# A unit's 24 narrow gate matmuls dealt out between its wide matmuls on TensorE

## The chip, the cores and the metric

The kernel runs on all eight cores of one Trainium2 chip. Each core works on its own tokens and reads what it needs of the rest; nothing is exchanged between cores. The metric is the device time of the slowest core in microseconds, as the median of several runs. The profile is one profiled execution of the slowest core (core 6 here).

## The reference

A pre-norm block over x of shape (2, 4096, 256): local attention, then a feed-forward part with product keys ("PEER"). What matters here is the second part, for each token and each of 8 heads:

```python
sim = einsum('pbnhd,hkpd->pbnhk', q, keys_p)          # 2 halves x 64 keys
scores, idx = top_k(sim, 8)
all_scores = scores[0][..., :, None] + scores[1][..., None, :]
sc, pk = top_k(all_scores.reshape(..., 64), 8)        # 8 experts of 4096
hmid = einsum('bnd,bnhkd->bnhk', inputs, down[indices])
hmid = sigmoid(sc) * gelu(hmid)
out = einsum('bnhk,bnhkd->bnd', hmid, up[indices])
```

## The kernel before

The kernel does not gather the rows of `down` and `up`. It computes the hidden value of every one of the 4096 experts for every token, multiplies it by a dense matrix of gates that is zero where an expert was not chosen, and multiplies the product by `up`. A core has 1024 tokens, in GROUPS = 4 groups of 256. A group's work is cut into ST = 16 steps, called units here, and each unit has three kinds of matmul on TensorE:

- `hidden(d)` (line 836): 12 wide matmuls, 256 moving columns in float32r, 256 experts times 256 tokens. They write `ps_hid` (two banks), and ScalarE turns it into the grid with a GELU (line 982).
- `gates(q)` (line 849): 24 narrow matmuls, 64 moving columns in bfloat16, three for each of 8 tokens, which multiply one-hot rows (`rows_hot`) by one-hot columns times gate values (`cols_gate`, in three bfloat16 parts). They write `ps_gate` (two banks). VectorE multiplies the grid by the result (`weigh`, line 1348).
- `add_up(r, s)` (line 818): 12 wide matmuls that add 256 experts' outputs to `ps_y`. They need the weighed grid split into a rounded part (`wgt_hi`, ScalarE, line 1002) and a rest (`wgt_lo`, GpSimd, line 613; in the last group VectorE).

The groups overlap. The loop `experts` runs r from -2 to 4 and s from 0 to 15; at (r, s) TensorE does `hidden` for group r+2, the gates of group r+1 and the adding up of group r. So the stages differ in what a unit holds:

- stage -2: only `hidden` (9 units), and the choice of the first group's experts.
- stage -1: 12 wide of `hidden` (none in the first unit) and 24 narrow.
- stages 0 and 1: 12 wide of `hidden`, 24 narrow, and 12 wide of `add_up` (none in the first unit).
- stage 2: 24 narrow and 12 wide of `add_up`; in the first unit the 12 wide are the last `hidden`.
- stage 3: 12 wide of `add_up`.

At s = 0 and s = 8 of the stages up to 1 `choice_scores` (line 788) stands ahead of the unit, 8 fp32 records of 512 columns; three transposes (line 801) close some units, and four (line 698) stand in the thirteenth.

The order on TensorE is written out by hand and waits stand in it as semaphore counts. Ahead of its first matmul `gates(q)` waits for `hits_ready` and `first_ready` (VectorE), `cols_ready` (GpSimd) and `gated` (VectorE has weighed two units back). VectorE makes the one-hots of unit q+1 once `gate_done` says that unit q-1 is through, since the one-hot buffers are two; then it weighs unit q-1, multiplies the first two gate parts of unit q+1 (line 1328), and does one slice of the next choice of experts (lines 1244 to 1301).

Of the kernel before, what the change touches and what calls it, by code (L numbers as in the profile page):

```python
# [19 lines left out]
def window_attention_peer_kernel(  # L20
# [29 lines left out]
    HC = H // P  # L50
# [20 lines left out]
    HK = NK // 2  # L71
    ST = 16
    CS, PS = CH // ST, P // ST
# [3 lines left out]
    with ctx:  # L77
        def sb(name, shape, dt=f32):
            return ctx.enter_context(nc.sbuf_tensor(name, shape, dt))

        def sem(name):
            return ctx.enter_context(nc.semaphore(name))
# [64 lines left out]
        rows_hot = [sb(f"rows_hot{i}", [P, P, PS], bf16) for i in range(2)]  # L147
        cols_hot = [sb(f"cols_hot{i}", [P, 2 * HK, PS], bf16) for i in range(2)]
        cols_gate = [sb(f"cols_gate{i}", [P, 3, 2 * HK, PS], bf16) for i in range(2)]
# [79 lines left out]
        ps_gate = [bank[5], bank[6]]  # L229
# [94 lines left out]
        hits_ready = sem("hits_ready")  # L324
        first_ready = sem("first_ready")
        cols_ready = sem("cols_ready")
        gate_done = sem("gate_done")
        gated = sem("gated")
        hid_done = sem("hid_done")
# [4 lines left out]
        y_done = sem("y_done")  # L334
# [10 lines left out]
        def is_group(g):  # L345
            return 0 <= g < GROUPS

        def wait(eng, s, value):

            if value > 0:  # L350
                eng.wait_ge(s, value)
# [20 lines left out]
        def hidden_at(r, s_):  # L372

            if r == -2:
                left = ST - AHEAD
                return [AHEAD + k for k in range(left) if (ST * (k + 1) - 1) // left == s_]
            d = ST * (r + 2) + s_ - 1
            return [d] if ST <= d < ST * GROUPS else []
# [11 lines left out]
        SPLIT_AT = (TS + 5, 5)  # L390
        TANH_AT = 7
        DVE_PARTS = 2
        POOL_FROM, FLOAT_AT = 2, 6
        LAST_GATES = ST * (GROUPS - 1)

# [121 lines left out]
        def _(pool):  # L517
# [99 lines left out]
            def gate_rows(q, n, s_):  # L617
# [5 lines left out]
                wait(pool, gate_done, q - 1)  # L623
                m = DVE_PARTS
                shape = [P, 3 - m, 2 * HK, PS]
# [18 lines left out]
        def _(pe):  # L644
            mm = nc.tensor.matmul
# [43 lines left out]
            def group_input(g):  # L689

                if g > 0:
                    wait(pe, ct_read, 2 * g - 1)
                wait(pe, bt_read, g)
                wait(pe, bt_split, g)
                wait(pe, lnb_in[g % 2], 16 * (g // 2 + 1))
                for c in range(HC):
                    for u in range(2):
                        last = nc.tensor.transpose(ps_bt[:, c, u * P:(u + 1) * P], lnb[g % 2][:, u, c * P:(c + 1) * P], ident[:, :])  # L698
                last.then_inc(bt_done, 1)
# [80 lines left out]
            def choice_scores(n):  # L780

                wait(pe, bt_read, n // 2 + 1)
                wait(pe, topi_ready, UNITS * n)
                if n == 0:
                    pe.wait_ge(fold_copied, 4)
                for m in range(2):
                    for c in range(HC):
                        last = mm(ps_sim[m][:, :], lnbT[:, c, n % 2 * P:(n % 2 + 1) * P], fold[:, c, m * 512:(m + 1) * 512],  # L788
                                  start=(c == 0), stop=(c == HC - 1))
                    last.then_inc(sim_done, 1)  # L790

            def turn_codes(n):

                wait(pe, codes_ready, n + 1)
                wait(pe, tanh_ready, n + 1)
                g = min((n + 1) // 2 + 1, GROUPS)
                wait(pe, bt_read, g)
                wait(pe, bt_split, g)
                wait(pe, ct_read, n)
                for a_ in range(3):  # L800
                    last = nc.tensor.transpose(ps_ct[:, a_, :], codes[:, a_, :, :].rearrange("p d s -> p (d s)"), ident[:, :])  # L801
                last.then_inc(ct_done, 1)

            def add_up(r, s_):

                if r == GROUPS - 1:
                    wait(pe, last_split, s_ + 1)
                else:
                    wait(pe, wgt_split, ST * r + s_ + 1)
                wait(pe, up_in[s_ % 4], 16 * (4 * r + s_ // 4 + 1))  # L810
                if s_ == 0:
                    wait(pe, y_added, r)
                hi_p = up_hi[:, CS * H * s_:CS * H * (s_ + 1)].rearrange("p (c d) -> p c d", c=CS)
                lo_p = up_lo[s_ % 4][:, :].rearrange("p (c d) -> p c d", c=CS)
                terms = [(u, w[:, c, u * P:(u + 1) * P], t_[:, c, :]) for c in range(CS) for u in range(2)
                         for w, t_ in ((wgt_hi[s_ % 2], hi_p), (wgt_hi[s_ % 2], lo_p), (wgt_lo[s_ % 2], hi_p))]
                for m, (u, w, t_) in enumerate(terms):
                    last = mm(ps_y[:, u, :], w, t_, start=(s_ == 0 and m == 0),  # L818
                              stop=(s_ == ST - 1 and m == len(terms) - 1))
                last.then_inc(y_done, 1)  # L820

            def hidden(d):

                g, s_ = d // ST, d % ST
                if d == 0:
                    pe.wait_ge(table_rounded, ST)
                if s_ == 0:
                    wait(pe, bt_split, g + 1)
                wait(pe, down_in[s_ % 4], 16 * (d // 4 + 1))
                wait(pe, gel_ready, d - 1)  # L830
                for c in range(CS):
                    hi, lo = down_hi5[:, s_, :, c, :], down_lo4[s_ % 4][:, :, c, :]
                    terms = [(w[:, k, :], x_[g % 2][:, k, :]) for k in range(HC)
                             for w, x_ in ((hi, ln_hi), (hi, ln_lo), (lo, ln_hi))]
                    for m, (w, x_) in enumerate(terms):
                        last = mm(ps_hid[s_ % 2][:, c * GT:(c + 1) * GT], w, x_,  # L836
                                  start=(m == 0), stop=(m == len(terms) - 1))
                last.then_inc(hid_done, 1)

            def gates(q):  # L840

                s_ = q % ST
                wait(pe, hits_ready, q + 1)
                wait(pe, first_ready, q + 1)
                wait(pe, cols_ready, min(q + 1, LAST_GATES))
                wait(pe, gated, q - 1)
                for j in range(PS):
                    for m in range(3):
                        last = mm(ps_gate[s_ % 2][:, j * 2 * HK:(j + 1) * 2 * HK], rows_hot[s_ % 2][:, :, j],  # L849
                                  cols_gate[s_ % 2][:, m, :, j], start=(m == 0), stop=(m == 2))  # L850
                last.then_inc(gate_done, 1)

            def experts(half, par):
                r = 2 * half + par
                for s_ in range(ST):
                    u = s_ // TS
                    if is_group(r + 2) and s_ % TS == 0:
                        choice_scores(2 * (r + 2) + u)
                    if s_ == 0 and is_group(r - 1):
                        add_up(r - 1, ST - 1)  # L860
                    if is_group(r + 3) and s_ == INPUT_AT:
                        group_input(r + 3)
                    for d in hidden_at(r, s_):
                        hidden(d)
                    if is_group(r + 1):
                        gates(ST * (r + 1) + s_)
                    if s_ > 0 and is_group(r):
                        add_up(r, s_ - 1)
                    if is_group(r + 1) and s_ == CODES_AT[1]:
                        turn_codes(2 * (r + 1) + 1)  # L870
                    if is_group(r + 2) and s_ == CODES_AT[0]:
                        turn_codes(2 * (r + 2))
                    if r == GROUPS:
                        break
            most_sums()
            for d in range(BEFORE_SUMS):
                hidden(d)
            last_two_sums()
            for d in range(BEFORE_SUMS, AHEAD):
                hidden(d)  # L880
            rounds(-2, GROUPS, experts)


# [156 lines left out]
        def _(dve):  # L1040
# [279 lines left out]
            def first_parts(q, n, s_):  # L1320
# [4 lines left out]
                wait(dve, hits_ready, q + 1)  # L1325
                m = DVE_PARTS if q < LAST_GATES else 3
                shape = [P, m, 2 * HK, PS]
# [122 lines left out]
```

## Time and profile before

| | |
|---|---|
| runs (3) | median 782.01 us, 781.84 to 783.1 |
| profiled execution, slowest core (6) | span 781.2 us, some 0.8 us under the median of the runs |
| spans of the eight cores | 776.0 to 781.2 us |
| mean granted TensorE clock by core | 0.855 to 0.879 |
| TensorE busy | 693.7 us (89%), 4728 matmuls |
| VectorE busy | 598.3 us (77%) |
| GpSimd, ScalarE busy | 317.5 us (41%), 290.8 us (37%) |
| narrow gate matmuls | 1536 |
| wide matmuls of `hidden` and `add_up` | 768 and 768 |
| chain that ended last | PE 57%: L849 24%, L818 16%, L836 12% |

A matmul stands in the trace as two records, the weight load (PEld) and the matmul (PE). They are pipelined: a record is longer than the distance to the next one, so distances between starts or between ends give the rate, and not the length of a record. The granted clock is 1.00 at 2.4 GHz and 0.50 at 1.2 GHz.

### The profile page before, as it was taken

What the parts mean: (1) busy time and instruction counts of PE and PEld (TensorE: products, weight loads), DVE (VectorE), ACT (ScalarE), POOL (GpSimd) and SP (SyncE); (2) the same over time, 40 slices, a digit from 0 to 9 for tenths busy, and PEclk for the clock granted to TensorE, in tenths of its full rate; (3) what the DMA queues carried; (4) which work ended last, traced back from release to release, by engine and by line L of the source; (5) the groups of instructions that cost most, each with busy time, mean ns of one, the idle gap of its engine ahead of it and who ended that gap; (6) DMA issues with size and microseconds to landing.
All of it is one profiled execution on the core that took longest, in us unless ns stands there. A gap on an engine that the chain in (4) does not pass through costs nothing.

```text
span 781.2 us, 13851 instructions; the slowest of 8 cores (776.0 to 781.2 us)
## 1 busy us (share of the span) xinstructions
PE 693.7 (89%) x4728; PEld 648.2 (83%) x4728; DVE 598.3 (77%) x1920; ACT 290.8 (37%) x718; POOL 317.5 (41%) x276
## 2 busy tenths in 40 slices
PE   3897797877777867969999999999999999999998
PEld 2786786776667757758989899899899899999997
DVE  3699999999999997699878777476467566755533
ACT  2586676666766742451102222132122122111122
POOL 4034655646646451463232433525343444332200
PEclk9899999899998996986978888898888898777789
DMA  6057523233222201553212222222122221112134
GB/s 149 9 153 216 171 88 111 81 107 108 84 70 80 68 1 42 159 177 97 59 52 81 68 95 72 77 83 82 68 81 82 68 82 55 55 55 68 55 110 120
DMA packets 46677, 69.07 MB, mean 88 GB/s; under 512 B 5264, under 2 KB 21648, under 8 KB 46608
## 3 DMA queue, kind: packets, MB, share of 16 engines
q1 hardware_dynamic: 46608, 68.20, 29.1%
q8 instruction: 38, 0.62, 0.3%
q14 instruction: 31, 0.25, 0.1%
HBM read 56.64 MB, written 11.53 MB: 87 GB/s over the span
## 4 chain that ended last, share of the span: by engine, by line
PE 57%; DVE 4%; issue 0%; ACT 0%; POOL 0%; DVEq 0%; POOLq 0%
PE bank L849 24%; PE bank L818 16%; PE bank L836 12%; PE bank L788 3%; PE bank L762 1%; DVE topi L1250 1%; PE bank L801 1%; DVE besti L1272 0%; DVE hot L1288 0%; DVE pos L1275 0%; DVE best L1267 0%; PE bank L698 0%; DVE pair L1265 0%; DVE rows_hot L1317 0%; POOL cols_gate L626 0%
## 5 line engine op out<-in xcount | busy, mean ns | idle before, releaser
L849 PE MATMUL bank<-cols_gate,rows_hot 128*128 128x64 bf16 x1536 | 199.3, 303 | 3.5 <-POOL cols_gate L626 3.5
L849 PEld LDWEIGHTS bank<-cols_gate,rows_hot 128*128 128x128 bf16 x1536 | 182.8, 147 | 7.8 <-issue 4.3
L613 POOL TENSOR_TENSOR wgt_lo<-grid,wgt_hi 128x512 fp32r<-128x512 f32 x48 | 72.0, 1501 | 181.8 <-ACT wgt_hi L1002 179.7
L1317 DVE TENSOR_TENSOR rows_hot<-iota_rows,codesT 128x1024 bf16<-128x1024 bf16 x64 | 49.0, 766 | 114.4 <-PE bank L849 109.8
L1002 ACT ACTIVATE wgt_hi<-grid 128x512 fp32r<-128x512 f32 x64 | 40.5, 633 | 192.3 <-PE bank L818 175.8
L713 PE MATMUL bank<-ln_hi,wgt_lo 128*128 128x256 f32 x272 | 64.8, 321 | 45.0 <-DVE ln_lo L1153 45.0
L713 PEld LDWEIGHTS bank<-ln_hi,wgt_lo 128*128 128x128 f32 x272 | 50.0, 214 | 56.8 <-DVE ln_lo L1153 56.8
L818 PE MATMUL bank<-up_hi,wgt_hi 128*128 128x256 f32 x256 | 90.4, 353 | 1.0 <-DVE xres L1307 0.9
L982 ACT ACTIVATE grid<-bank 128x512 f32<-128x512 f32 x64 | 38.5, 601 | 134.8 <-PE bank L836 128.2
L836 PE MATMUL bank<-ln_hi,down_hi 128*128 128x256 f32 x256 | 87.4, 342 | 1.2 <-DMA down_lo<-down_lo_scratch 1.2
L818 PE MATMUL bank<-up_hi,wgt_lo 128*128 128x256 f32 x256 | 86.0, 336 | 0.0
L569 POOL TENSOR_TENSOR hot<-hot,flat 128x512 f32<-128x512 f32 x31 | 39.7, 1279 | 112.6 <-DVE flat L1143 112.6
L818 PE MATMUL bank<-up_lo,wgt_hi 128*128 128x256 f32 x256 | 85.3, 333 | 0.0
L836 PE MATMUL bank<-ln_lo,down_hi 128*128 128x256 f32 x256 | 82.0, 320 | 0.0
L836 PE MATMUL bank<-ln_hi,down_lo 128*128 128x256 f32 x256 | 81.2, 317 | 0.0
L626 POOL TENSOR_TENSOR cols_gate<-cols_hot,gate 128x512 bf16<-128x512 bf16 x48 | 52.5, 1093 | 61.3 <-DVE cols_hot L1317 61.3
L1348 DVE TENSOR_TENSOR grid<-grid,bank 128x512 f32<-128x512 f32 x64 | 68.8, 1076 | 5.3 <-PE bank L849 5.3
L818 PEld LDWEIGHTS bank<-up_hi,wgt_hi 128*128 128x128 f32 x256 | 61.2, 239 | 2.9 <-DVE wgt_lo L1337 2.7
L836 PEld LDWEIGHTS bank<-ln_hi,down_hi 128*128 128x128 f32 x256 | 60.1, 235 | 3.6 <-DMA down_lo<-down_lo_scratch 2.4
L818 PEld LDWEIGHTS bank<-up_hi,wgt_lo 128*128 128x128 f32 x256 | 62.4, 244 | 0.0
L818 PEld LDWEIGHTS bank<-up_lo,wgt_hi 128*128 128x128 f32 x256 | 61.9, 242 | 0.2 <-issue 0.2
L836 PEld LDWEIGHTS bank<-ln_lo,down_hi 128*128 128x128 f32 x256 | 59.8, 233 | 1.2 <-issue 1.2
(146 smaller groups left out, 1572.9 us busy)
## 6 DMA issues: line engine op xcount, KB each, us to landing
down_lo<-down_lo_scratch SPq DMA_DIRECT2D x64, 256.0 KB, 2.9
up_lo<-up_lo_scratch SPq DMA_DIRECT2D x64, 256.0 KB, 2.7
flat<-x_tiles SPq DMA_DIRECT2D x34, 256.0 KB, 3.1
grid<-down_t SPq DMA_DIRECT2D x16, 256.0 KB, 4.0
down_lo_scratch<-down_lo SPq DMA_DIRECT2D x16, 256.0 KB, 3.8
grid<-up_c SPq DMA_DIRECT2D x16, 256.0 KB, 4.3
up_lo_scratch<-up_lo SPq DMA_DIRECT2D x16, 256.0 KB, 3.0
flat<-w_query SPq DMA_DIRECT2D x4, 512.0 KB, 9.4
```

The costliest lines, as they stand in the source:

```text
L569: g.tensor_tensor(acc_mid[:, 0, :], acc_mid[:, 0, :], l2, ALU.add).then_inc(stats_added, 1)
L613: g.tensor_tensor(wgt_lo[s_ % 2][:, :, :].rearrange(tokens, b=ST), grid[d // ST % 2][:, :, s_, :, :].rearrange("p b c t -> p c b t"), wgt_ ...
L626: g.tensor_tensor(cols_gate[s_ % 2][:, m:3, :, :], cols_hot[s_ % 2][:, :, :].unsqueeze(1).broadcast_to(shape), gate3[u][:, m:3, j:j + PS]. ...
L713: last = mm(ps_g[:, m, :], w, x_, start=(t_ == 0), stop=(t_ == len(terms) - 1))
L788: last = mm(ps_sim[m][:, :], lnbT[:, c, n % 2 * P:(n % 2 + 1) * P], fold[:, c, m * 512:(m + 1) * 512], start=(c == 0), stop=(c == HC - 1))
L818: last = mm(ps_y[:, u, :], w, t_, start=(s_ == 0 and m == 0), stop=(s_ == ST - 1 and m == len(terms) - 1))
L836: last = mm(ps_hid[s_ % 2][:, c * GT:(c + 1) * GT], w, x_, start=(m == 0), stop=(m == len(terms) - 1))
L849: last = mm(ps_gate[s_ % 2][:, j * 2 * HK:(j + 1) * 2 * HK], rows_hot[s_ % 2][:, :, j], cols_gate[s_ % 2][:, m, :, j], start=(m == 0), sto ...
L982: a(grid[d // ST % 2][:, :, d % ST, :, :].rearrange("p b c t -> p c b t"), ps_hid[d % 2][:, :].rearrange("p (c b t) -> p c b t", c=CS, b=S ...
L1002: a(wgt_hi[s_ % 2][:, :, :].rearrange(tokens, b=ST), grid[r % 2][:, :, s_, :, :].rearrange("p b c t -> p c b t"), ACT.Copy).then_inc(wgt_r ...
L1317: last = v.tensor_tensor(hits[s_ % 2][:, :, :], iota[:, :, :], codesT[u][:, a_, j:j + PS].unsqueeze(1).broadcast_to(iota.shape), ALU.is_equal)
L1348: v.tensor_tensor(block_, block_, ps_gate[b % 2][:, :].rearrange("p (t s c) -> p t s c", s=ST, c=CS), ALU.mult).then_inc(gated, 1)
```

## The change

The 24 narrow matmuls of a unit no longer stand in one run between `hidden` and `add_up`. `hidden` and `add_up` get three arguments (the unit `q` whose gates are to be dealt out, a position, and how many per wide matmul), and after each wide matmul they call `gates` for the next one or two. `per` is 1 where the unit has 24 wide matmuls and 2 where it has 12; a unit without any keeps its run. The four waits of `gates` stand ahead of its first narrow matmul, now behind the unit's first wide one; `gate_done` is raised by the last. `hid_done` and `y_done` are raised by the last wide matmul as before. The matmuls, their operands and their number stay the same.

```diff
+        PARTS = 3
-            def add_up(r, s_):
+            def add_up(r, s_, q=None, at=0, per=0):
...
-                last.then_inc(y_done, 1)
+                    if m == len(terms) - 1:
+                        last.then_inc(y_done, 1)
+                    gates(q, at + m * per, at + (m + 1) * per)
...
-            def hidden(d):
+            def hidden(d, q=None, at=0, per=0):
...
-                last.then_inc(hid_done, 1)
+                        k = c * len(terms) + m
+                        if k == CS * len(terms) - 1:
+                            last.then_inc(hid_done, 1)
+                        gates(q, at + k * per, at + (k + 1) * per)
...
-            def gates(q):
-
+            def gates(q, first, end):
+
+                if q is None or first >= min(end, PS * PARTS):
+                    return
                 s_ = q % ST
-                wait(pe, hits_ready, q + 1)
-                wait(pe, first_ready, q + 1)
-                wait(pe, cols_ready, min(q + 1, LAST_GATES))
-                wait(pe, gated, q - 1)
-                for j in range(PS):
-                    for m in range(3):
-                        last = mm(ps_gate[s_ % 2][:, j * 2 * HK:(j + 1) * 2 * HK], rows_hot[s_ % 2][:, :, j],
-                                  cols_gate[s_ % 2][:, m, :, j], start=(m == 0), stop=(m == 2))
-                last.then_inc(gate_done, 1)
+                if first == 0:
+                    wait(pe, hits_ready, q + 1)
+                    wait(pe, first_ready, q + 1)
+                    wait(pe, cols_ready, min(q + 1, LAST_GATES))
+                    wait(pe, gated, q - 1)
+                for k in range(first, min(end, PS * PARTS)):
+                    j, m = divmod(k, PARTS)
+                    last = mm(ps_gate[s_ % 2][:, j * 2 * HK:(j + 1) * 2 * HK], rows_hot[s_ % 2][:, :, j],
+                              cols_gate[s_ % 2][:, m, :, j], start=(m == 0), stop=(m == PARTS - 1))
+                    if k == PS * PARTS - 1:
+                        last.then_inc(gate_done, 1)
...
-                    for d in hidden_at(r, s_):
-                        hidden(d)
-                    if is_group(r + 1):
-                        gates(ST * (r + 1) + s_)
-                    if s_ > 0 and is_group(r):
-                        add_up(r, s_ - 1)
+                    units, adds = hidden_at(r, s_), s_ > 0 and is_group(r)
+                    q = ST * (r + 1) + s_ if is_group(r + 1) else None
+                    both = 3 * HC * CS * (len(units) + adds)
+                    per = -(-PS * PARTS // both) if both and q is not None else 0
+                    at = 0
+                    for d in units:
+                        hidden(d, q, at, per)
+                        at += 3 * HC * CS * per
+                    if adds:
+                        add_up(r, s_ - 1, q, at, per)
+                        at += 3 * HC * CS * per
+                    if q is not None:
+                        gates(q, at, PS * PARTS)
```

## Rows read from the trace of the kernel before

**Rows 1.** The page, its first line.
```profile
span 781.2 us, 13851 instructions; the slowest of 8 cores (776.0 to 781.2 us)
```
**Rows 2.** Stages -1 (in halves), 0 and 1, 2: busy time, granted clock.
```profile
core 6: us, PE busy (x) PEld busy (x) DVE busy (x) ACT busy (x) POOL busy (x), PEclk, DMA share, GB/s
353.40:398.30 44.90, 44.85 (x299) 41.48 (x299) 40.22 (x118) 5.61 (x15) 14.08 (x14) 0.77 0.22 62
398.30:442.80 44.50, 44.50 (x306) 41.99 (x304) 35.19 (x113) 8.33 (x20) 12.21 (x13) 0.81 0.24 72
442.80:670.00 227.20, 227.20 (x1579) 218.60 (x1578) 147.32 (x451) 46.19 (x99) 97.20 (x84) 0.85 0.24 75
670.00:750.00 80.00, 80.00 (x568) 78.98 (x568) 44.92 (x62) 11.04 (x22) 22.65 (x19) 0.74 0.20 57
```
**Rows 3.** Chain in stage -1: start us, us, what.
```profile
383.21 1.43 PE bank L836 x12
...
389.01 2.95 PE bank L849 x24
391.96 5.11 PE bank L788 x8
...
417.87 0.44 PE bank L698 x4
...
422.70 2.66 PE bank L836 x12
...
438.09 3.44 PE bank L788 x8
```
**Rows 4.** Waits of VectorE from 398 to 750 us: total us, times, longest.
```profile
DVE rows_hot L1317 <- PE bank L849: 107.7, 47, 7.1
```
**Rows 5.** Timeline of PE at clock 1.00: start, us, instruction (narrow windows).
```profile
511.04 0.28 PE L836 MATMUL bank<-ln_hi,down_lo 128*128 128x256 f32 x1
511.16 0.32 PE L849 MATMUL bank<-cols_gate,rows_hot 128*128 128x64 bf16 x1
...
511.16 0.45 PE L849 MATMUL bank<-cols_gate,rows_hot 128*128 128x64 bf16 x2
...
513.61 0.66 PE L849 MATMUL bank<-cols_gate,rows_hot 128*128 128x64 bf16 x4
514.02 0.37 PE L818 MATMUL bank<-up_hi,wgt_hi 128*128 128x256 f32 x1
```
**Rows 6.** Timeline of PEld at clock 1.00, the same place.
```profile
510.92 0.19 PEld L836 LDWEIGHTS bank<-ln_hi,down_lo 128*128 128x128 f32 x1
511.16 0.14 PEld L849 LDWEIGHTS bank<-cols_gate,rows_hot 128*128 128x128 bf16 x1
```
**Rows 7.** Timeline of PE at clock 0.50, stage 2.
```profile
713.53 0.41 PE L818 MATMUL bank<-up_hi,wgt_lo 128*128 128x256 f32 x1
713.75 0.33 PE L849 MATMUL bank<-cols_gate,rows_hot 128*128 128x64 bf16 x1
...
713.75 0.46 PE L849 MATMUL bank<-cols_gate,rows_hot 128*128 128x64 bf16 x2
...
716.21 0.66 PE L849 MATMUL bank<-cols_gate,rows_hot 128*128 128x64 bf16 x4
716.63 0.56 PE L818 MATMUL bank<-up_hi,wgt_hi 128*128 128x256 f32 x1
```
**Rows 8.** Timeline of PEld at clock 0.50, the same place.
```profile
713.74 0.30 PEld L849 LDWEIGHTS bank<-cols_gate,rows_hot 128*128 128x128 bf16 x3
```
**Rows 9.** Timeline of VectorE, one unit's fixed part, stage -1.
```profile
412.05 0.69 DVE L1317 TENSOR_TENSOR rows_hot<-iota_rows,codesT 128x1024 bf16<-128x1024 bf16 x1 [1.36 <-PE bank L849]
...
412.99 1.06 DVE L1348 TENSOR_TENSOR grid<-grid,bank 128x512 f32<-128x512 f32 x1
413.97 0.77 DVE L1328 TENSOR_TENSOR cols_gate<-cols_hot,gate 128x1024 bf16<-128x1024 bf16 x1
```
**Rows 10.** Chain at the start of stage 3.
```profile
747.70 4.03 PE bank L818 x24
...
751.75 0.70 DVE xres L1307
```

## The prediction

> **What bounds the kernel now.** I read the spans of the cores first, then the page, the stages, the chain of waits, and last single records at the borders between narrow and wide matmuls. The slowest core spans 781.2 us [rows 1]. In stages 0, 1 and 2 TensorE has a matmul in flight all the time: 227.20 busy in 227.20 us, 80.00 in 80.00, and stage -1 is as full (44.85 of 44.90, 44.50 of 44.50) [rows 2]. VectorE, next in line, waited 107.7 us for the gate matmuls from 398 to 750 us [rows 4]. So what the change does to TensorE's rate is what it does to the time. From 353 to 750 us that is 396.6 us.
>
> Two things set the rate. One is the clock. Twelve wide matmuls take 1.43 us where it is full and up to 2.66 us where it is low, but a run of 24 narrow ones takes 2.95 us in both cases [rows 3]: 0.12 us each, so the low level costs the wide ones alone. The mean granted clock is 0.85 in stages 0 and 1, where a unit has 24 wide and 24 narrow, and 0.74 to 0.81 where it has 12 wide [rows 2]. A change that mixes them could keep the clock up. The other is what a border between the kinds costs, and the change takes a unit from two or so of these borders to 24 or 48.
>
> **A border, at the full clock.** The last wide matmul starts at 511.04 and ends at 511.32, the first narrow one ends at 511.48: 0.16 us from end to end; the next narrow one ends at 511.61, 0.13 later. At the other border the last narrow one ends at 514.27 and the first wide one at 514.39: 0.12 [rows 5]. So wide, narrow, wide takes 0.28 us, against 0.24 for one of each inside runs (1.43/12 and 2.95/24 [rows 3]). Wide, narrow, narrow, wide takes 0.41 by ends; I take 0.40, as the two ends are each rounded, against 0.36. Where the 0.04 comes from shows in the weight loads: the one for the last wide matmul stands at 510.92, 0.12 ahead of its matmul, but the first narrow one's stands at 511.16, when the wide matmul ahead (511.04) has been streaming for 0.12 us [rows 5, 6]. It was not loaded under it. At the low clock it is the same with larger numbers: that load stands at 713.74, 0.21 behind the wide matmul's start at 713.53 [rows 7, 8].
>
> The Trainium skill ("TensorE: Matmul & The Clock Gate", section "Part 2: What happens when you issue a matmul") has the next weights loaded while this tile's matmul runs. By that rule the border costs nothing and one pair takes 0.24 us; in these records it is so within a run and at narrow to wide, but not at wide to narrow.
>
> **A border, at the low clock.** Wide to narrow: ends 713.94 and 714.08, 0.14. Narrow to narrow: 714.21, 0.13. Narrow to wide: 716.87 and 717.19, 0.32 [rows 7]. So a pair takes 0.46 us and a wide one with two narrow ones 0.59 by ends; I take 0.57 (again for the rounding). A unit of 12 wide then takes 6.8 us at the low clock and 4.8 at the full one; a unit of 24 pairs 11.0 and 6.7.
>
> **Which level holds.** Today the clock falls about a narrow run and comes back within the wide run behind it; no row shows what an even mix does. I bound it by both levels. At the full level the mix keeps wide work coming every 0.28 or 0.40 us, far denser than a run of 24 narrow ones, so I let the full level hold once it is there. At the low level the mix has no dense wide stretch left that lifts it, so I let it stay low until something dense comes: the scores (L788, 8 records, 3.44 us at the full clock, 5.11 when entered low [rows 3]).
>
> **The sum.**
> - Stage -1, units 0 to 7 (44.9 us now [rows 2]). Unit 0 has no wide matmul and stays a bare run, 2.95 us, behind which the clock is low. Seven units at 6.8 are 47.6, the transposes 0.6, the scores 5.1: 56.2, so +11.3.
> - Stage -1, units 8 to 15 (44.5 now): full behind the scores. Eight at 4.8 are 38.4, transposes 0.8 (0.44 for four [rows 3]), scores 3.4: 42.6, so -1.9. At the low level 61, +16.5.
> - Stages 0 and 1 (227.2 now): 30 units of 24 pairs at 0.28 are 201.6 and two of 4.8 are 9.6. Three scores take 10.3, sixteen transposes 1.7, the two 12-matmul runs that stay at the border of a stage 2.9: 226.1, so -1.1. By the bounds of a pair (0.24 as in runs, 0.29 if the late load pushes the next one too) it is -30 to +6.
> - Stage 2 (80.0 now): 16 at 4.8 and 0.3 for transposes are 77.1, so -2.9; at the low level 109, +29.
> - Start of stage 3: the last gates now end with `add_up` of unit 14, not before it. Behind them come VectorE's weighing (1.06 us [rows 9]), ScalarE's rounding and a subtraction of the same 128x512, an estimate of 0.6 to 1.1 each; TensorE is covered by 12 wide ones (1.43) and the 0.70 us of line 1307 with its waits that is there anyway [rows 10]. I add 0.5.
>
> Together +5.9 on 781.2: 787.1. The median lies 0.8 over the span, so 788 us.
>
> **What is hidden.** `gate_done` comes up to a unit's half later and the gates' waits stand earlier, so VectorE has one unit from `gate_done` of q-1 to the first narrow of q+1 where it had nearly two. Its fixed part runs from 412.05 to 414.74, 2.7 us [rows 9], against 4.8 us for the shortest full unit; with its slice of the choice it has 40.22 us of work in the eight units of 44.9 and 35.19 in the next [rows 2], 5.0 and 4.4 each. That is close to 4.8: in stage -1 a full-clock unit can't become faster than about 5. If it did fall behind, the narrow matmul and all wide ones behind it would wait. In stages 0 to 2 VectorE has 147 of 227 us and 45 of 80. GpSimd's and ScalarE's parts are further off. SP's loads of the low table parts wait on `hid_done` and `y_done` for a piece three units back: covered.
>
> **Rivals.**
> - Border free and clock full: pairs at 0.24 and wide ones with two narrow at 0.36 give 198 us in stages 0 and 1 (-29) and 70 in stage 2 (-10). In stage -1 the low mix then takes 0.22 + 0.24 a wide one, 5.5 a unit, and its first half 47.2 (+2); the second is held by VectorE at some 4.7 a unit (-3). With the 0.5, that is -39.5: 743 us. For it: within runs the loads hide [rows 3]. Against it: the late loads [rows 6, 8]. Chance 0.17. This is what the Trainium skill's rule quoted above would bring.
> - The mix of two narrow to one wide does not hold the full level: +16.5 in place of -1.9, +29 in place of -2.9: 838 us; if it falls part of the way, between 800 and 838. For it: these stages have the lowest clock now. It decides wherever one low stretch starts, since nothing in stage 2 lifts it. Chance 0.28.
> - Pairs fall too: 30 units at up to 11.0 us in place of 6.7, up to +129. For it: nothing but that the level is unseen. Chance 0.07.
> - VectorE's late one-hots stall TensorE in stage -1: 0.2 us a unit, 2 to 3 us over the stage: 791 us. For it: 5.0 us of work a unit in the first half; against it: there the low clock gives 6.8. Chance 0.05.
>
> **How the numbers follow.** The forecast has 0.43: 788, by itself 765 (pair at 0.25) to 798 (0.29 and a slower VectorE). What this kernel's measurement can tell from no change is about 0.2%, 1.6 us. The forecast's own spread puts 0.13 of its chance under that, 0.09 within it and 0.21 over it. Faster: 0.17 + 0.13 = 0.30. Same: 0.09. Slower: 0.28 + 0.07 + 0.05 + 0.21 = 0.61. The range goes down to 757 (a free border with part of the clock) and up to 838 (second rival whole).
>
> **What would show it.** Weight loads of narrow matmuls that stand about 0.12 us behind each wide one's start, and pairs at 0.28; a flat clock of 0.50 from unit 1 to unit 7 of stage -1 with units of 6.8 us; 1.00 through stages 0, 1, with units of 6.7 us; stage 2 either flat at 1.00 or flat at 0.50. I am wrong if pairs take 0.24, if the low mix lifts itself, or if the clock swings inside the mix.

## The result, and the profile after

The changed kernel is slower: ratio 1.049 to the kernel before, 95% interval 1.042 to 1.056, medians 824.66 us and 782.56 us. The forecast was 788 us with a range of 757 to 838. The direction held, but the size was missed, +42 us against +6. That the range holds the time is luck: its upper end was the price of the second rival (stage 2 and half of stage -1 at the low clock), which did not come; what came instead lies in stages 0 and 1. (Ratios leave disturbed runs out; one of the four of this kernel, 848.5 us, was one.)

The page of the profile after, its first line:

```profile
span 822.9 us, 13851 instructions; the slowest of 8 cores (808.6 to 822.9 us)
```

The stages tell more. Core 5 (the slowest), the same four stretches as [rows 2], cut at the same matmuls, and the rest to the end; the clock is the third number from the right:

```profile
354.30:410.70 56.40, 55.95 (x289) 45.14 (x290) 38.24 (x118) 5.58 (x15) 13.64 (x14) 0.52 0.18 51
410.70:452.80 42.10, 42.10 (x305) 36.16 (x304) 34.74 (x112) 7.81 (x19) 11.50 (x12) 1.00 0.27 76
452.80:714.10 261.30, 260.97 (x1579) 219.48 (x1578) 160.11 (x450) 46.25 (x99) 91.35 (x83) 0.84 0.22 65
714.10:789.50 75.40, 75.40 (x580) 67.92 (x579) 59.14 (x65) 11.63 (x23) 23.93 (x19) 1.00 0.22 63
789.50:822.90 33.40, 27.95 (x206) 26.15 (x205) 13.36 (x19) 10.02 (x16) 0.00 (x0) 0.95 0.47 126
```

| stretch | before | forecast | after, core 5 |
|---|---|---|---|
| stage -1, units 0 to 7 | 44.9 | 56.2 | 56.4 |
| stage -1, units 8 to 15 | 44.5 | 42.6 | 42.1 |
| stages 0 and 1 | 227.2 | 226.1 | 261.3 |
| stage 2 | 80.0 | 77.1 | 75.4 |
| the rest to the end | 31.2 | 31.7 | 33.4 |

Four of the five came out within 2 us. Everything that was missed lies in stages 0 and 1: 35 us. The same stretch on core 2, whose whole span is 808.6 us, took less, and the spans fall in two sets:

```profile
450.70:701.00 250.30, 249.21 (x1579) 210.51 (x1577) 162.18 (x450) 46.13 (x99) 91.90 (x83) 0.93 0.22 67
```

```profile
core 0: 821.4 us, clock 0.874
core 1: 822.2 us, clock 0.872
core 2: 808.6 us, clock 0.901
core 3: 809.5 us, clock 0.901
core 4: 821.1 us, clock 0.872
core 5: 822.9 us, clock 0.870
core 6: 809.4 us, clock 0.903
core 7: 808.6 us, clock 0.899
```

So there are three causes to find: what a pair costs, why the clock of core 2 is 0.93 and not 1.00, and what cores 0, 1, 4 and 5 have that the others lack.

**The border.** Core 5 in stage 0 at clock 1.00, first the matmuls, then the weight loads (start, us, instruction):

```profile
480.22 0.32 PE L858 MATMUL bank<-cols_gate,rows_hot 128*128 128x64 bf16 x1
480.31 0.36 PE L839 MATMUL bank<-ln_hi,down_lo 128*128 128x256 f32 x1
480.52 0.31 PE L858 MATMUL bank<-cols_gate,rows_hot 128*128 128x64 bf16 x1
480.60 0.36 PE L839 MATMUL bank<-ln_hi,down_hi 128*128 128x256 f32 x1
```

```profile
480.22 0.14 PEld L858 LDWEIGHTS bank<-cols_gate,rows_hot 128*128 128x128 bf16 x1
480.22 0.25 PEld L839 LDWEIGHTS bank<-ln_hi,down_lo 128*128 128x128 f32 x1
480.51 0.14 PEld L858 LDWEIGHTS bank<-cols_gate,rows_hot 128*128 128x128 bf16 x1
480.52 0.25 PEld L839 LDWEIGHTS bank<-ln_hi,down_hi 128*128 128x128 f32 x1
```

From one wide record to the next is 0.29 us, for one wide and one narrow matmul, called a pair here. The narrow weight load (480.51) stands 0.20 behind the wide matmul's record (480.31), and the wide one's load right behind it: both wait for the matmul ahead. In [rows 5, 6] only the first narrow one of a run had this. Whole units of 24 pairs take 7.05 us, 0.294 a pair, the very top of the bound (0.29) and not the 0.28 that was used.

**The low level.** In units 1 to 7 of stage -1 the same core repeats a wide one with two narrow ones every 0.56 to 0.57 us, 6.80 us a unit, at clock 0.50 from end to end:

```profile
389.79 0.45 PE L858 MATMUL bank<-cols_gate,rows_hot 128*128 128x64 bf16 x2
389.99 0.56 PE L839 MATMUL bank<-ln_hi,down_lo 128*128 128x256 f32 x1
390.35 0.45 PE L858 MATMUL bank<-cols_gate,rows_hot 128*128 128x64 bf16 x2
390.56 0.56 PE L839 MATMUL bank<-ln_hi,down_hi 128*128 128x256 f32 x1
```

**The stretch that fell.** On core 2 units 28, 29 and 30 (stage 0) take 8.3, 10.3 and 11.2 us. The clock falls in the second and is 0.50 in the third, and it stays there up to the scores behind unit 31:

```profile
537.60:545.90 8.30, 7.21 (x51) 6.15 (x50) 6.10 (x25) 3.25 (x6) 3.35 (x6) 1.00 0.26 69
545.90:556.20 10.30, 10.30 (x49) 8.33 (x50) 5.23 (x14) 0.86 (x2) 2.47 (x2) 0.58 0.13 49
556.20:567.40 11.20, 11.20 (x50) 8.95 (x50) 5.59 (x23) 1.43 (x4) 2.31 (x2) 0.50 0.16 47
```

What stands ahead of it is the only wait of TensorE in these stages, for GpSimd. It stands at this place on all eight cores, and all eight fall to 0.50 behind it. Its length is 1.1 us on the four cores at 1.00, and 0.3 to 0.4 us on the other four, which were at 0.81 by then. Core 2, then core 5 (total us, times, longest):

```profile
PE bank L858 <- POOL cols_gate L627: 1.1, 1, 1.1
...
PE bank L858 <- POOL cols_gate L627: 0.3, 1, 0.3
```

ScalarE and GpSimd of core 2 there:

```profile
537.64 0.60 ACT L974 ACTIVATE ln_hi<-bank 128x512 fp32r<-128x512 f32 x1 [3.54 <-PE bank L699]
540.44 1.02 ACT L987 ACTIVATE lnbT<-bank,bs 128x256 f32<-128x256 f32 x2 [2.20 <-DVE ln_lo L1235]
541.35 0.63 ACT L1019 ACTIVATE wgt_hi<-grid 128x512 fp32r<-128x512 f32 x1
```

```profile
542.05 1.28 POOL L614 TENSOR_TENSOR wgt_lo<-grid,wgt_hi 128x512 fp32r<-128x512 f32 x1 [7.47 <-ACT wgt_hi L1019]
...
544.60 1.04 POOL L627 TENSOR_TENSOR cols_gate<-cols_hot,gate 128x512 bf16<-128x512 bf16 x1
```

Read from the end: GpSimd makes unit 29's `cols_gate` only at 544.60, since `wgt_lo` stands ahead of it in its queue; that waited for `wgt_hi`, and that stood on ScalarE behind the next group's input, where ScalarE waited 2.20 us for VectorE's `ln_lo`. In the kernel before, ScalarE waited for the same value 0.80 us in this unit:

```profile
523.83 0.60 ACT L957 ACTIVATE ln_hi<-bank 128x512 fp32r<-128x512 f32 x1 [4.20 <-PE bank L698]
525.23 1.02 ACT L970 ACTIVATE lnbT<-bank,bs 128x256 f32<-128x256 f32 x2 [0.80 <-DVE ln_lo L1218]
```

VectorE makes `ln_lo` 2.5 us after it starts on a unit in both kernels (521.98 to 524.51 before, 537.20 to 539.71 after), and it starts when `gate_done` comes. Before, that was 1.2 us ahead of the transposes that ScalarE waits for (523.20). Now `gate_done` comes at the end of the unit and VectorE starts 0.2 us behind them (536.99). TensorE, for its part, now needs `cols_gate` behind the first wide matmul of unit 29, where it had all 12 of `hidden` to do before.

**The third level.** On core 5 the clock is 0.81 from unit 24 to 28 and from unit 32 to 41, where a unit takes 7.76 us. One such unit:

```profile
595.50:603.30 7.80, 7.80 (x51) 6.75 (x50) 4.59 (x9) 1.66 (x4) 2.75 (x2) 0.81 0.21 47
```

The 35 us of core 5 then are: 720 pairs at 0.294 in place of 0.28, 10; units 28 to 31 at 47.9 us in place of 33.1 (three at 7.05 and one of 11.9 with the scores), 15; the rest, some 10, the 0.81 level (0.7 us a unit). Core 2 has the first two: the forecast's 226.1, 9.9 and 14 are 250.0 against 250.3 read.

### The profile page after: what moved, and what is told of

It reads as the page before. It is cut to its first block, busy times and chain, and to the rows that moved or that the text cites. A ratio compares the mean times of both kernels' runs of the same rounds, so it can differ in the third digit from the quotient of the medians.

```text
span 822.9 us, 13851 instructions; the slowest of 8 cores (808.6 to 822.9 us)
## 1 busy us (share of the span) xinstructions
PE 734.9 (89%) x4728; PEld 639.7 (78%) x4728; DVE 625.4 (76%) x1920; ACT 291.4 (35%) x718; POOL 312.4 (38%) x276
## 4 chain that ended last, share of the span: by engine, by line
PE 57%; DVE 5%; issue 1%; POOL 1%; ACT 0%; DVEq 0%; POOLq 0%
PE bank L858 26%; PE bank L839 14%; PE bank L819 13%; PE bank L789 3%; PE bank L763 1%; DVE topi L1267 1%; DVE hot L1297 1%; PE bank L802 0%; DVE besti L1289 0%; DVE hot L1305 0%; POOL cols_gate L627 0%; DVE rows_hot L1334 0%; DVE pos L1291 0%; DVE best L1284 0%; DVE pair L1282 0%
## 5 line engine op out<-in xcount | busy, mean ns | idle before, releaser
L858 PE MATMUL bank<-cols_gate,rows_hot 128*128 128x64 bf16 x1536 | 386.7, 313 | 5.0 <-POOL cols_gate L627 5.0
L858 PEld LDWEIGHTS bank<-cols_gate,rows_hot 128*128 128x128 bf16 x1536 | 191.6, 152 | 60.8 <-issue 7.7
L614 POOL TENSOR_TENSOR wgt_lo<-grid,wgt_hi 128x512 fp32r<-128x512 f32 x48 | 66.1, 1377 | 202.8 <-ACT wgt_hi L1019 202.8
L839 PE MATMUL bank<-ln_hi,down_hi 128*128 128x256 f32 x256 | 101.6, 397 | 2.1 <-DMA down_lo<-down_lo_scratch 2.1
L839 PE MATMUL bank<-ln_hi,down_lo 128*128 128x256 f32 x256 | 99.5, 389 | 0.0
L839 PE MATMUL bank<-ln_lo,down_hi 128*128 128x256 f32 x256 | 99.4, 388 | 0.0
L819 PE MATMUL bank<-up_lo,wgt_hi 128*128 128x256 f32 x256 | 92.1, 360 | 0.0
L819 PE MATMUL bank<-up_hi,wgt_lo 128*128 128x256 f32 x256 | 91.9, 359 | 0.0
L1334 DVE TENSOR_TENSOR cols_hot<-iota_cols,codesT 128x512 bf16<-128x512 bf16 x64 | 66.0, 1031 | 0.0
L839 PEld LDWEIGHTS bank<-ln_hi,down_lo 128*128 128x128 f32 x256 | 64.6, 252 | 0.0
```

What stands on the lines that cost most here:

```text
L614: g.tensor_tensor(wgt_lo[s_ % 2][:, :, :].rearrange(tokens, b=ST), grid[d // ST % 2][:, :, s_, :, :].rearrange("p b c t -> p c b t"), wgt_ ...
L839: last = mm(ps_hid[s_ % 2][:, c * GT:(c + 1) * GT], w, x_, start=(m == 0), stop=(m == len(terms) - 1))
L1334: last = v.tensor_tensor(hits[s_ % 2][:, :, :], iota[:, :, :], codesT[u][:, a_, j:j + PS].unsqueeze(1).broadcast_to(iota.shape), ALU.is_equal)
```

## The experiments

**e1: the wait taken away.** ScalarE rounds the weighed grid first and then does the next group's input.

```diff
-                    if is_group(r + 3) and s_ == INPUT_AT:
-                        group_high(r + 3)
-                        group_scaled(r + 3)
                     if is_group(r):
...
                           grid[r % 2]..., ACT.Copy).then_inc(wgt_rounded, 1)
+                    if is_group(r + 3) and s_ == INPUT_AT:
+                        group_high(r + 3)
+                        group_scaled(r + 3)
```

> The changed kernel, with one order changed on ScalarE: in the thirteenth unit of stage 0 the rounding of the weighed grid (wgt_hi) stands ahead of the two passes for the next group's input (ln_hi, lnbT), not behind them. Theory A: the low clock in units 28 to 31 of the changed kernel was set off by one wait: TensorE's first narrow matmul of unit 29 waited some 1.1 us for GpSimd's cols_gate, which stood behind wgt_lo, which waited for the late wgt_hi; the mix then never lifts the clock again until the scores. Without that wait units 28 to 30 take 7.05 us each at clock 1.00 in place of 8.3, 10.3 and 11.2, and unit 31 12 in place of 17.6: some 14 us less, 794 us on cores that show no level of 0.81. Theory B: the mix of narrow and wide itself lets the clock fall now and then (as a current limit would), and the wait is beside the point: a low stretch stays somewhere in stages 0 and 1, and the time stays at 809 to 825 us.

Ratio 1.028 (1.022 to 1.034), median 808.68 us. Core 2 spans 794.1 us, and its stages 0 and 1, and units 28 to 30 in them, hold the full clock:

```profile
450.60:686.60 236.00, 236.00 (x1579) 202.22 (x1577) 162.06 (x450) 46.26 (x99) 92.92 (x83) 1.00 0.24 71
537.60:558.70 21.10, 21.10 (x145) 18.33 (x145) 17.01 (x59) 4.81 (x10) 8.49 (x9) 1.00 0.24 76
```

14.3 us less than the 250.3 above: theory A. The 236.0 is also the forecast's 226.1 with 720 pairs at 0.294 (9.9). One wait of 1.1 us had cost 14, since the mix did not bring the clock back. On no core does TensorE wait in stages 0 to 2 of e1, and none falls to 0.50 there. Cores 4 and 5 (803.2 and 806.3 us) show the 0.81 level from stage -1 to unit 23, so theory B has a part that this run does not remove: 12 us between cores.

**e2 and e3: the parts.** e2 leaves stages 0 and 1 in runs; e3 also units 0 to 7 of stage -1. `step` 0 is the old order.

```diff
+                    step = 0 if r in (0, 1) else 1                                  # e2
+                    step = 0 if r in (0, 1) or (r == -1 and s_ < TS) else 1         # e3
...
+                    if not step and q is not None:
+                        gates(q, 0, PS * PARTS)
```

> The changed kernel, but stages 0 and 1 (24 wide and 24 narrow a unit) keep the old order: hidden, one run of 24 narrow, add_up. Stages -1 and 2 are dealt out, two narrow behind each wide. By the terms read so far: first half of stage -1 +11.5 (seven units of 6.80 us at clock 0.50), second half -2.4, stages 0 and 1 nothing, stage 2 -4.6, start of stage 3 +0.5 to +1: 787 us, 0.6% over the kernel before. Rival: the low clock of the first half has no other cause than the bare run of unit 0, so another phase of it may let the mix start full and the time fall to 777.

Ratio 1.010 (1.0025 to 1.0175), median 794.39 us on a chip where the kernel before had 785.45. The rival did not come: the first half of stage -1 starts low again and takes as long as in the changed kernel. Core 2 of e2, stage -1 in halves, stages 0 and 1:

```profile
351.40:408.30 56.90, 56.47 (x289) 45.28 (x289) 38.19 (x118) 5.57 (x15) 13.63 (x14) 0.52 0.17 53
408.30:451.70 43.40, 43.40 (x316) 37.55 (x314) 35.50 (x113) 8.42 (x20) 11.83 (x13) 1.00 0.23 73
451.70:672.50 220.80, 220.80 (x1567) 213.52 (x1565) 144.46 (x450) 45.92 (x99) 92.02 (x83) 0.88 0.24 76
```

> As the one before, and units 0 to 7 of stage -1 keep the old order too; only units 8 to 15 of stage -1 and all of stage 2 are dealt out. If the mix pays only where the clock is full when it starts and costs only where it is low: -2.4 and -4.6 with +0.5, 775.5 us, ratio 0.992. If the gains of those stages are given back later (VectorE or the end), 782 us, ratio 1.000.

Ratio 0.995 (0.991 to 0.999), median 781.4 us; 0.992 was expected and lies inside. The gain of the stages that start full is small, and by its interval only just clear of nothing; on core 0 the second half of stage -1 takes 43.5 us and stage 2 75.4, both at 1.00, against 44.5 and 80.0 before. On cores 4 to 7 of e3 (775.3 to 779.7 us against 767.5 to 772.0) the 0.81 level stood again in the stretches that would have been at 1.00.

**e4: both kinds of one type.** This is e1 with one more edit: the wide matmuls read the upper halves of their words as bfloat16, so products of `hidden` and `add_up` are coarser. Sizes, order and waits are those of e1.

```diff
+            def half(ap):
+                return ap.bitcast(bf16)[:, 1:2 * ap.shape[1]:2]
-                    last = mm(ps_y[:, u, :], w, t_, ...
+                    last = mm(ps_y[:, u, :], half(w), half(t_), ...
-                        last = mm(ps_hid[...], w, x_,
+                        last = mm(ps_hid[...], half(w), half(x_),
```

> The kernel of the first run of this call, with the wide matmuls of hidden and add_up fed with the upper halves of their float32r words read as bfloat16 (so its products are coarser): the same sizes, order and waits, but both kinds of matmul now have one type. Theory A: the narrow weight load is late because it follows a float32r matmul of another type: then it stands some 0.00 to 0.02 us behind the wide one's start in place of 0.20, and a pair takes 0.24 to 0.25 us in place of 0.295 at the full clock. Theory B: it is late behind any wide matmul (what counts is 256 columns in the array ahead of it, or the order): then it stays 0.20 behind, and the pair at 0.295.

735.36 us (a single run), against 808.68 for e1 with float32r. Core 1, matmuls and weight loads:

```profile
453.95 0.28 PE L861 MATMUL bank<-cols_gate,rows_hot 128*128 128x64 bf16 x1
454.04 0.30 PE L842 MATMUL bank<-ln_hi,down_lo 128*128 128x256 bf16 x1
454.18 0.28 PE L861 MATMUL bank<-cols_gate,rows_hot 128*128 128x64 bf16 x1
454.28 0.30 PE L842 MATMUL bank<-ln_hi,down_hi 128*128 128x256 bf16 x1
```

```profile
454.04 0.14 PEld L861 LDWEIGHTS bank<-cols_gate,rows_hot 128*128 128x128 bf16 x1
454.19 0.10 PEld L842 LDWEIGHTS bank<-ln_hi,down_hi 128*128 128x128 bf16 x1
```

The narrow load stands with the wide matmul (454.04), and a pair takes 0.237 us (0.23 and 0.24 here). Theory A: what makes the load late is the change from float32r to bfloat16, not the 256 columns. Nor does this mix keep the low level: units 1 and 2 of stage -1 stand at 0.50 (the second takes 5.15 us), unit 3 has 0.90 on average, and from unit 4 on it is 1.00 with 4.3 us. At the starts of stages 0 and 2 the clock dips behind a wait of 0.8 and of 0.3 us (units 17 and 49) and comes back within two units.

**e5 to e9: fewer borders.** The narrow matmuls stand behind every `step` wide ones, `step * per` at a time. All have e1's order on ScalarE; all but e5 have units 0 to 7 of stage -1 in runs.

```diff
-                    gates(q, at + m * per, at + (m + 1) * per)
+                    if step and (m + 1) % step == 0:
+                        gates(q, at + (m + 1 - step) * per, at + (m + 1) * per)
...
+                    step = 6 if both > 12 else 1          # e5, e6: 6 and 6 where a unit has 24 wide
+                    step = 12 if both > 12 else 1         # e7: 12 and 12
+                    step = 6 if both > 12 else 3          # e8: and 3 wide, 6 narrow where it has 12
+                    step = 12 if both > 12 else 3         # e9
```

> The kernel with ScalarE's new order, and in the units of 24 wide matmuls six narrow ones stand behind each six wide ones (4 borders each way in place of 24). If a border pair costs 0.053 us (0.295 against 0.242 in runs) wherever it stands, such a unit takes 5.8 + 4 x 0.053 = 6.0 us at clock 1.00 in place of 7.05; 30 units give 31 us, 763 us on cores without the 0.81 level, if six narrow in a row (0.73 us) don't let the clock fall. If the gain of the full clock needs the one-by-one order, the clock swings again as in the kernel before and a unit takes 6.6.

> As the one before, and units 0 to 7 of stage -1 in the old order. It should take another 11 us off: 752 us without the 0.81 level, ratio to the kernel before some 0.965. Rival: the fuller clock of stages 0 and 1 brings the 0.81 level on more cores, whose wide matmuls then cost 0.131 in place of 0.119 us, and the slowest core gives back up to 9 us.

> As e6_best, but in the units of 24 wide ones twelve narrow stand behind hidden and twelve behind add_up (2 borders each way). If only borders count, a unit takes 5.9 us and the time is 3 us under e6_best. If twelve narrow in a row (1.45 us) are enough to let the clock fall in some units, those take up to 7.3 and the time is over e6_best.

> As e6_best, but where a unit has 12 wide matmuls (second half of stage -1, stage 2) six narrow stand behind each three wide ones, in place of two behind each one. By the border's price a unit takes 4.37 + 4 x 0.05 = 4.55 in place of 4.73 us at the full clock, over 24 units 4 us less. If the coarser mix lets the clock fall in one of these stretches it stays low and costs up to 2.1 us a unit, up to 50 us.

> The two best sizes together: twelve narrow behind twelve wide in the units of 24 wide ones, six narrow behind three wide in the second half of stage -1 and in stage 2, the old order in the first half of stage -1. A unit of 24 wide takes 5.85 us in place of 5.91 of the run before (30 units, 2 us): ratio 0.950 to the kernel before.

| kernel | median us | ratio, interval |
|---|---|---|
| e5 | 774.62 | 0.982 (0.975 to 0.990) |
| e6 | 754.05 | 0.963 (0.958 to 0.968) |
| e7 | 750.23 | 0.958 (0.954 to 0.962) |
| e8 | 746.2 | 0.953 (0.948 to 0.958) |
| e9 | 745.53 | 0.951 (0.948 to 0.955) |

The kernels before of these runs had 783.49 and 784.3 us. Stages 0 and 1 in e6 (core 4) and e7 (core 0), to be held against 227.2 at 0.85 before and 236.0 at 1.00 in e1:

```profile
435.70:637.40 201.70, 201.70 (x1578) 189.56 (x1576) 162.79 (x450) 46.22 (x99) 94.03 (x83) 1.00 0.27 85
```

```profile
436.70:636.60 199.90, 199.90 (x1579) 190.45 (x1578) 150.23 (x449) 46.38 (x99) 92.96 (x83) 1.00 0.27 85
```

On all eight profiled cores of e6, e7, e8 and e9 the clock is 1.00 from unit 9 to the last unit with gates. The one-by-one order was not needed for it: with as many wide ones between, it also held with twelve narrow ones in a row. A unit takes 5.90 us with six and six and 5.84 with twelve and twelve, against 5.81 for a run of 24 at the full clock: three more border pairs cost 0.09, 0.03 each, while 24 alone-standing ones cost (7.05 - 5.81) / 23 = 0.054 each. e5 against e1 is the comparison with this edit alone: 0.982 against 1.028. e8 shows the same where a unit has 12 wide ones (core 2, second half of stage -1, then stage 2), 4.48 us a unit in place of 4.73, and no fall of the clock:

```profile
391.30:431.50 40.20, 40.20 (x306) 36.83 (x304) 35.60 (x114) 7.70 (x19) 12.06 (x13) 1.00 0.25 79
...
632.70:704.50 71.80, 71.80 (x579) 68.93 (x577) 60.59 (x65) 11.63 (x23) 23.61 (x20) 1.00 0.21 63
```

The rival of e8 (a fall worth up to 50 us) did not come. e9 against e8 is within both intervals. e5 missed its 763 us in the median. On its profile cores 0 to 3 (770.2 to 772.5 us, clock 0.880 to 0.893) stood over cores 4 to 7 (758.9 to 761.3), with 0.81 from unit 24 to 47; two of its five runs, with no core over 764.1 us, took 765.6 and 766.3.

**e10: does the mix keep the level it meets?**

```diff
-                    step = 0 if r == -1 and s_ < TS else 12 if both > 12 else 3
+                    step = 0 if r == -1 and s_ < 3 else 12 if both > 12 else 3
```

> As e9, but the mix of stage -1 begins at unit 3 and not at unit 8. It asks whether the mix keeps the level it meets. If so, a core whose clock is 1.00 at unit 3 has 1.00 and 4.5 us in units 3 to 7 (2 to 3 us less than e9), and one whose clock is 0.50 there has 0.50 and some 6.3 us in all five (6 us more); the slowest core is of the second kind if there is one. If the mix has a level of its own, all cores show the same clock in these units, whatever they had at unit 3.

Ratio 0.958 (0.954 to 0.962), median 749.27 us. Units 3 to 7, from 369 to 388 us, on a core of either kind, core 0 and then core 4:

```profile
369.00:388.00 19.00, 19.00 (x117) 17.77 (x116) 14.43 (x66) 1.80 (x3) 3.54 (x5) 0.50 0.15 42
...
369.00:388.00 19.00, 19.00 (x154) 18.28 (x153) 18.22 (x81) 2.60 (x5) 5.46 (x8) 1.00 0.18 56
```

Cores 0, 1, 2, 3, 5 and 7 have 0.50 in all of it and 117 matmuls, cores 4 and 6 have 1.00 and 154, and nothing lies between. In e9 (the old order there) the same stretch has 0.74 to 0.93 on all eight. Cores 4 and 6 span 736.9 and 735.1 us, the others 742.5 to 746.9. The mix keeps its level, and with eight cores the slowest is one at the low one. Which level that is was settled a little late: on cores 1, 2, 3 and 5 the clock still stood at 1.00 for the first 0.4 to 1.0 us of unit 3, behind the 24 narrow ones of unit 2, and fell then.

**e11: ScalarE's order alone,** the edit of e1 on the kernel before.

> The kernel before with ScalarE's new order alone. TensorE's first narrow of unit 29 had no wait there, so the time should stay: ratio 1.000. If it falls by over 0.3%, part of the gain of the mixed kernels was ScalarE's order and not TensorE's.

Ratio 0.999 (0.9965 to 1.002): by itself ScalarE's order gains nothing. Whether the grouped kernels e5 to e9 need it, as the one-by-one kernel did, was not run.

## Why the prediction was wrong in size, step by step

- *TensorE's rate is the time.* Held: the spans follow from the stages, and the waits added are short. They are 1.1 us in stage 0 (0.3 on core 5), some 0.4 us in the first half of stage -1 (busy 55.95 of 56.40) and 0.9 at the start of stage 3 (1.8 against 0.9). Only the first had a price far over its length.
- *A border pair, 0.28 us at the full clock, 0.24 to 0.29 as bounds.* The mechanism was right (the load that is not made under the wide matmul) and e4 named its cause, the type. The size was off: 0.294. The late load pushes the next wide one's load too, which the forecast had kept as a bound only. 30 units of 7.05 us against the 201.6 of the sum: +9.9 us. The Trainium skill's rule in "TensorE: Matmul & The Clock Gate", section "Part 2: What happens when you issue a matmul", that the next weights load while this tile's matmul runs, holds in e4 with its 0.237 and within runs; in the kernel's own mix of types the 0.294 stands against it. The first rival, pairs at 0.24, did not come.
- *Wide with two narrow: 4.8 us a unit at the full clock, 6.8 at the low one.* Measured 4.73 and 6.80. A unit of 24 pairs at the low level: 11.0 in the third rival, 11.20 measured.
- *The low level stays until the scores.* Right in stage -1 (0.52 over the half, 56.4 us against 56.2), and e10 shows it apart. *The full level holds once there.* Right in the second half of stage -1 and in stage 2; the second rival (838 us) did not come. In stages 0 and 1 it held only while nothing disturbed it.
- *What is hidden: "GpSimd's and ScalarE's parts are further off."* This is the step that failed. VectorE's own slack was worked out, but not what stands behind it in the thirteenth unit of stage 0: ln_lo, lnbT, wgt_hi, wgt_lo and cols_gate on three queues. The late `gate_done` used up what slack there was, and TensorE waited 1.1 us. By the forecast's own rule for the low level that had to cost all units up to the next scores, three to four of them. e1 gave the 14 us back. The third rival ("pairs fall too", for which the forecast saw nothing) is what happened for these units.
- *The third level, 0.81.* Not in the forecast at all. It cost the slowest core some 10 us here and 12 in e1, and its cause stays open.
- *Start of stage 3, +0.5.* It is +2.2 on core 5, where the clock was 0.61 on average from 793 to 797 us, behind the longer wait, and +0.8 on core 2 (32.0 us).

## What to carry to other kernels

If matmuls that keep TensorE's clock up and ones that don't alternate, even them out in groups and not one by one: the clock stayed full with groups of six and twelve as well, while each pass from float32r to bfloat16 and back costs 0.03 to 0.05 us here. With all else equal, six and six gave 0.982 (e5) where one and one gave 1.028 (e1), some cores of both being at 0.81 for a while. A mix that neither lifts nor lowers the clock can sit at either level: look at what level it starts from on every core, and price each stall in it by the stretch up to the next dense work, not by its own length. When a completion signal moves to the end of a unit, follow it through every queue of that unit, in the unit that has the most extra work.

## What the runs showed of the hardware

- A weight load of bfloat16 behind a float32r matmul of 256 columns is not made under it. It stands 0.12 us behind the start of the last of a run at the full clock and 0.21 at the low one [rows 5 to 8], which is about what one such matmul takes there (1.43/12 and 2.66/12), and 0.20 in the mix at 1.00. Behind a bfloat16 one of the same 256 columns it starts with it (e4).
- A low clock of 0.50 held for 48.5 us on a core whose TensorE had a matmul in flight for 48.05 of them (core 5, 357.3 to 405.8 us, units 1 to 7 of stage -1).
- In the mixed stretches a granted clock of 0.81 appeared, for tens of microseconds, on some cores and not on others of the same four: cores 0, 1, 4 and 5 in the changed kernel, 0.81 in all of 595.5 to 640 us, and 1.00 on cores 2 and 6 there. A pair of the mix then takes 0.323 us in place of 0.294 (7.76/24), and a wide matmul within a run 0.134 in place of 0.12 (e5, core 0). The Trainium skill ("TensorE: Matmul & The Clock Gate", section "Part 1: The HAM clock gate (the "warmup" mystery)") tells of 13/16 of the full clock on a whole die once three of its cores run dense matmuls. The 0.81 agrees with it; that two cores of a die of four had it and the other two did not, with the same work, does not. No run here shows what sets it off, or why one execution of the changed kernel (813.58 us, cores within 3 us, clock 0.896 to 0.909) was without it.
